# A software pipeline's steady slots: written out, or as a loop of two slots with register waits

**Profile.** One profiled execution on the slowest core, in us unless ns is written; L12 is line 12 of the kernel. 1 busy time (PEld: TensorE's weight loads), 2 busy tenths in 40 slices (PEclk: granted clock), 3 DMA queues, 4 the chain that ended last, 5 costly groups with the idle time before them and its releaser, 6 DMA issues.

```text
span 3168.6 us, 122639 instructions
## 1 busy us (share of the span) xinstructions
PE 2981.7 (94%) x54804; PEld 2222.0 (70%) x54932; DVE 2317.8 (73%) x4958; ACT 644.9 (20%) x1165; POOL 1045.9 (33%) x1520
## 2 busy tenths in 40 slices
PE   3899999999999999999999999999999999999996
PEld 2667767777767767777777777767767677677774
DVE  7877777777777777777777777777777777777775
ACT  2212112122122122122122122122122121121121
POOL 2133333333333333333332332333333323323333
PEclk9999999999999999999999999999999999999998
DMA  5221121221121121221121221221211221212211
GB/s 178 70 44 44 45 47 38 46 52 44 42 51 41 43 52 38 46 52 38 46 52 37 46 52 34 47 51 38 49 49 41 44 49 40 47 44 43 49 41 30
DMA packets 384427, 153.91 MB, mean 49 GB/s; under 512 B 352800, under 2 KB 361632, under 8 KB 383904
## 3 DMA queue, kind: packets, MB, share of 16 engines
q1 hardware_dynamic: 383904, 146.05, 19.7%
HBM read 45.32 MB, written 16.78 MB: 20 GB/s over the span
## 4 chain that ended last, share of the span: by engine, by line
PE 92%; issue 4%; DVE 3%; DMA 1%; ACT 0%; POOL 0%; SPq 0%; POOLq 0%; DVEq 0%; ACTq 0%
PE bank L768 22%; PE bank L769 21%; PE bank L770 21%; PE bank L1046 7%; PE bank L909 3%; PE bank L865 3%; PE bank L847 3%; PE bank L726 2%; PE bank L880 2%; PE bank L1001 2%; PE bank L1018 2%; PE bank L833 2%; PE bank L977 2%; DMA work<-work 1%; PE bank L1033 1%
## 5 line engine op out<-in xcount | busy, mean ns | idle before, releaser
L1324 DVE TENSOR_SCALAR work<-bank,column 128x256 f32<-128x256 f32 x512 | 222.6, 475 | 345.9 <-PE bank L770 345.3
L768 PE MATMUL bank<-xaT,wq_hi 128*128 128x128 f16 x2048 | 358.1, 220 | 9.0 <-DMA xaT<-xa_split 4.8
L770 PE MATMUL bank<-xaT,wq_lo 128*128 128x128 f16 x2048 | 358.2, 220 | 0.0
L769 PE MATMUL bank<-xaT,wq_hi 128*128 128x128 f16 x2048 | 358.2, 220 | 0.0
L768 PE MATMUL bank<-xaT,wk_hi 128*128 128x128 f16 x2048 | 357.1, 219 | 0.0
L769 PE MATMUL bank<-xaT,wk_hi 128*128 128x128 f16 x2048 | 357.0, 219 | 0.0
L770 PE MATMUL bank<-xaT,wk_lo 128*128 128x128 f16 x2048 | 356.9, 219 | 0.0
L768 PE MATMUL bank<-xbT,wb 128*128 128x128 f16 x2048 | 346.3, 219 | 1.1 <-DMA xbT<-work 1.1
L769 PE MATMUL bank<-xbT,wb 128*128 128x128 f16 x2048 | 346.3, 219 | 0.0
L770 PE MATMUL bank<-xbT,wb 128*128 128x128 f16 x2048 | 346.3, 219 | 0.0
L677 POOL TENSOR_TENSOR work<-work 128x512 f32<-128x512 f32 x128 | 176.7, 1381 | 424.3 <-DVE work L1442 424.3
(11 more groups left out here) (204 smaller groups left out, 8255.0 us busy)
## 6 DMA issues: line engine op xcount, KB each, us to landing
xin<-in_L_attn_a_x SPq DMA_DIRECT2D x64, 256.0 KB, 2.8
out<-work SPq DMA_DIRECT2D x64, 256.0 KB, 2.9
table<-in_tables SPq DMA_DIRECT2D x64, 192.5 KB, 2.6
work<-in_L_attn_a_Wq SPq DMA_DIRECT2D x1, 2048.0 KB, 9.0
work<-in_L_attn_a_Wk SPq DMA_DIRECT2D x1, 2048.0 KB, 14.5
wb<-in_L_attn_a_Wv SPq DMA_DIRECT2D x1, 2048.0 KB, 19.1
work<-in_L_attn_a_Wo SPq DMA_DIRECT2D x1, 2048.0 KB, 8.6
work<-work SPq DMA_TRANSPOSE x128, 2.7
```

The source lines that it names most:

```text
L768: nc.tensor.matmul(o, a[0], b[0], start=first, stop=False)
L769: nc.tensor.matmul(o, a[0], b[1], start=False, stop=False)
L770: return nc.tensor.matmul(o, a[1], b[0], start=False, stop=last)
L1324: last = nc.vector.tensor_scalar(qk[:, n, m, :].rearrange("p m t -> p (m t)"), bank[:, 256 * n:256 * n + 256], 0.0, e_[:, :], ALU.max, ALU ...
```

**Timings so far.**

| | before |
|---|---|
| median of 3 runs | 3170.35 us (3159.98 to 3174.79) |
| profiled execution, its own time | 3170.35 us |
| span of its profile | 3168.6 us |
| mean granted TensorE clock | 0.984 of full speed |
| TensorE matmul busy | 2981.7 us, 94% |
| VectorE busy | 2317.8 us, 73% |
| GpSimd, ScalarE busy | 1045.9 us, 644.9 us |
| instructions in the profile | 122639 |

**Task.**

```python
x = x + attn_a(layernorm(x))   # causal linear attention, 16 heads of 64, relu features, then @ Wo + bo
x = x + ffn(layernorm(x))      # absmax int8 quantisation of both sides, product, scales put back
x = x + attn_b(layernorm(x))   # q,k,v, rope, rank-16 maps, gated k, decaying state per head, out_w, layernorm
x = x + ffn(layernorm(x))

# attn_b, one step of the scan over the sequence
M = M * decay + einsum('bhr,bhd->bhrd', g_t * k_t * scale, v_t)
y = einsum('bhr,bhrd->bhd', q_t, M)
```

**Change tried.**

`FIRST_LOOP_SLOT` is 2 * 4 + 2 = 10 and `CHUNKS` is 64. Slots 0 to 9 and 64 to 67 stay written out. Slots 10 to 63 become a loop of 27 trips on every engine, with two slots in its body. At the top of each trip an engine computes all the counts in its row of `COUNTS`, each as `it * per + const`, into registers: 59 on TensorE, 12 on SyncE, 23 on GpSimd. The waits of the body compare with these registers. `hint_back_edge` puts an instruction at the top of every trip that announces the branch back at its end.

```diff
-            for s in range(CHUNKS + MAX_LAG):
+            for s in range(FIRST_LOOP_SLOT):
+                walk(Slot(eng, s))
+            with nc.Fori(FIRST_LOOP_SLOT // 2, CHUNKS // 2, engines=[eng.engine], hint_back_edge=True) as it:
+                registers = {(per, const): eng.snap(it * per + const) for per, const in COUNTS[name_of]}
+                for n in range(2):
+                    walk(Slot(eng, n, it, registers))
+            for s in range(CHUNKS, CHUNKS + MAX_LAG):
                 walk(Slot(eng, s))
```

**Estimate beforehand.** The prediction took TensorE, busy 94% of the span, to bound the kernel. 27 trips at 5.5 us (5 us register values, 0.5 us branch) add 149 us, giving 3319 us, range 3210 to 3460 us.

**Outcome.** Change in run time: +4.0%.

| | before | after |
|---|---|---|
| median | 3172.57 us (3159.98 to 3175.74, 4 runs) | 3298.21 us (3292.81 to 3299.97, 4 runs) |
| span of the profile | 3168.6 us | 3302.3 us |
| mean granted TensorE clock | 0.984 | 0.970 |
| ratio | | 1.040, 95% interval 1.0369 to 1.0432 |

The loop is 126 us slower. The forecast was 3319 us (3210 to 3460).

The account below looks back on a forecast made before the run.

Parts of the forecast that it names:

- TensorE sets the end, and its own stream adds almost one for one: Whole kernel: TensorE, busy 94% of the span, sets the time; waits of its own instruction stream add almost one for one.
- 59 register values at the top of each trip cost about 5 us: Top of each of 27 trips: register values computed in TensorE's stream, 4.7 to 9.4 us by price, taken as 5 us.
- The branch costs about 0.5 us more, hint or not: Loop's branch back: it breaks TensorE's instruction fetch stream, hint or not, adding about 0.5 us per trip.
- Little queued work hides them: Top of each trip: the matmuls ahead are short, 32 in 0.70 us, so they hide little of the added instructions.
- The strongest way to the other side: Loop: engines and TensorE's queue run ahead, hiding arithmetic; fixed fetch blocks save "issue" gaps; about 3155 us; chance of faster 0.08.

**Why the time was predicted right, and which steps were wrong.**

The time lay in the range and near the point: 3298 us measured, 3319 forecast. The forecast counted 27 trips at 5.5 us, 5 us for register values and 0.5 us for the branch, 149 us in all, and 126 came. But the two terms had their sizes swapped and the clock was not counted, so the agreement in the number is largely luck. What was right is that the loss would be TensorE's own instruction stream standing still where the loop goes back.

**The main cause.** TensorE's branch back stops its instruction stream for 3.6 us, 26 times, at a place where TensorE has nearly nothing queued, and the granted clock falls with it. That is 93 us of idle time. The lower clock adds about 48 us by an estimate: 3302.3 us at a mean granted clock of 0.970 against 3168.6 us at 0.984, so 99 us of full-speed time lost instead of 51. Read directly, the twelve wide matmuls behind the 26 gaps took 45 us more than before. At one of them they took 5.19 us at a granted clock of 0.52, where they had taken 2.75 us. Against that, TensorE's other waits for instructions fell from 50 to 35 us (10 us of false ones, from missing records, left out). The sum is 93 + 48 - 15 = 126 us; the two spans differ by 134. Three changes show the cause. With TensorE written out and the other engines looped, the kernel took 3182 us (3179 us for the kernel before on that chip). With the same loop cut behind four fp32 matmuls instead of behind short ones, it took 3162 us on the same chip. And with no loop, but a pause of 5.2 us made of semaphore instructions at the same place in every second slot, it took 3368 us (3179 us for the kernel before on its chip).

**"TensorE sets the end, and its own stream adds almost one for one."** Right. The whole loss is in TensorE's stream; the other engines' loops are worth 0.3% at most.

**"59 register values at the top of each trip cost about 5 us."** Wrong, the step that failed. The values are computed at the first wait that uses them, so they lie all over the trip, 54 operations, half of them among short matmuls; only two of them start between the branch and the trip's first matmul. The price of one was nearly right, but by luck: they stand 0.098 us apart, where 0.08 had been taken, from a wait that was none (last section). And in a loop with all of them, cut behind wide matmuls, the kernel took 3162 us, less than before. The prediction read the Python text as the order of the instructions. Written out without a branch, the same values went with 59 us more, which is taken up under what stays open.

**"The branch costs about 0.5 us more, hint or not."** The mechanism was right, the size wrong by seven times: 3.57 us in the median. The 3.0 us that TensorE already waited at worst in a dense stretch of the kernel before (ahead of L1018) was the better measure of one late block. The Trainium skill, Runtime: NRT & Kernel Launch, section Instruction fetch mechanics, says that a taken branch whose target is not in the window already fetched has to wait for a fetch of the target's page. The trace agrees: one fetch of 16384 bytes lies inside each of TensorE's 26 taken branches, the one that leaves the loop took 0.09 us, and on the other engines, with short bodies, a branch takes 0.05 to 0.06 us. That the hint would not remove the wait was right: without it the kernel took 3301 us.

**What the prediction left out: the clock.** It counted only idle time. The pause of 3.6 us also cost half of the speed for much of the 3.9 to 5.1 us that the next twelve wide matmuls took, about 48 us in all, more than a third of the loss.

**"Little queued work hides them."** Right, and it turned out to be the heart of it. Where the loop was cut, the matmuls ahead of the branch are short, and TensorE's sequencer, which walks through its instruction stream, reaches the branch when TensorE is nearly done with them. With the loop cut behind wide ones the sequencer reached the branch with 5.3 us of matmuls still to run, and the branch, 2.05 us there, cost nothing.

**"The strongest way to the other side": hidden arithmetic and fixed places of the fetch blocks, about 3155 us.** With the loop cut behind wide matmuls 3162 us was measured, 0.5% under the kernel before on its chip, with fewer "issue" waits and a mean granted clock of 0.989, which the forecast had not thought of. In the kernel as changed only the fewer waits for instructions elsewhere came (15 us), and the gaps at the branch outweighed them.

**What stays open.** The kernel that was written out with register values and no branch took 3239 us, 59 us over the kernel before on that chip. By the profiles its waits on "issue" were 37 us more, and an estimate from the mean granted clock (0.978 against 0.984) gives some 21 us. Its extra waits nearly all stand at one and the same place of a 256-instruction fetch block (58 gaps of over 0.4 us, 71 us in all, against 38 gaps and 39 us before, counted from 500 to 3100 us). Why these gaps were more and longer than with constants was not settled: as many other instructions per two slots, put behind the wide matmuls of the step `out`, gave only 3206 us. The branch took 3.57 us where the loop was cut behind short matmuls and 2.05 us behind wide ones, since its fetch began 1.0 us after it in the first case and 0.5 us before it in the second; what lets the fetch begin sooner is not shown.

**What to carry to other kernels.**

Before a long body is made a loop, look at where the branch back will stand on the engine that sets the end: price it as one late instruction fetch (3.6 us here) plus the clock that a pause lets fall, and then look whether that engine has longer work than this queued ahead of it. If it hasn't at the natural place, cut the loop inside the body, behind its widest operations; here the place of the cut alone was worth over 4% (1.040 of the time before against 0.9945). And read where values are really computed from the instructions in a trace, not from the source.

**What the runs showed of the hardware.**

- **Instruction fetch sets a rhythm on TensorE.** In the kernel before, each of the 38 gaps of over 0.4 us between 500 and 3100 us stands at the same place of a 256-instruction block of TensorE's stream (the count of its instructions up to the gap, modulo 256, is 192 to 196), and in each gap looked at a fetch had begun 2.2 to 3.0 us before it ended. A gap ends 1.2 to 1.7 us after its fetch has ended, much like the branch (1.4 to 1.5 us). In that stretch no two fetches of TensorE's stream began less than 3.4 us apart, and short matmuls use up a block faster than that. The largest one, in the chain of waits of the kernel before:

```profile
1172.01 0.70 PE bank L1018 x48
1172.71 2.98 issue
1175.69 0.31 PE bank L1018 x8
```

  The Trainium skill, Runtime: NRT & Kernel Launch, section Instruction fetch mechanics, has the stream refilled in blocks of 16 KiB, 256 instructions; the spacing of the gaps and the packets of 16384 bytes agree. It also calls the refill mostly hidden; in the stretches of short matmuls here it was not.

- **The blocks' place may be worth a few tenths of a per cent.** Two slots of the kernel before are 3488 instructions, 13.625 blocks, so the blocks wander against the work. In the loops each trip starts from the branch again. With the loop cut behind `out` only one gap over 1.3 us was left in that stretch (seven before), and the granted clock was 0.989 against 0.984; both go with the 0.5% that this kernel gained. That the blocks' place alone did it is not shown.

- **TensorE's sequencer runs far ahead where matmuls are wide**: with the loop cut behind `out` it was at the branch with 5.3 us of matmuls still to run, each of the 25 times that it was taken. Where the matmuls were short it reached the branch only as they ended.

- **A wait that was none.** The prediction priced an instruction by the 0.16 us that TensorE "waited" 63 times ahead of L909 in the trace of the kernel before. In that trace only 384 of the 512 matmuls of the line are recorded, in the trace after all 512, and there the gap is gone:

```profile
L909 PE MATMUL bank<-rhs_q,xqT x384: 379/379/631, 110.4 to 3163.5; 128*128 128x512 bf16 x192
```

  and after:

```profile
L915 PE MATMUL bank<-rhs_q,xqT x512: 379/379/634, 110.4 to 3297.1; 128*128 128x512 bf16 x171
```

  A small gap that is the same every time, ahead of a line with missing records, is a missing record.
